# Attention products of a head pair in one visit of four key tiles, with the quantiser's levels placed anew

### Which function is being tuned?

```python
x = x + layernorm(attention(layernorm(x)))
x = x + layernorm(ffn(layernorm(x)))
# attention, per head:
scores = (q @ k.T) / sqrt(192)
attn = softmax(scores, axis=-1)
o = attn @ v                      # out = sum over heads of o @ Wo.T + bo
# ffn: each weight w in blocks of 64
normalized = w / absmax(block)
w = NF4_CODE[searchsorted(bounds, normalized)] * absmax(block)
out = (silu(x @ w1.T) * (x @ w2.T)) @ w3.T
```

### What was edited?

All four key tiles of a pair are multiplied in one visit at tau 6 of the next step; the visit at tau 1 and its remainder after the last step are gone. VectorE's eight quantiser levels are issued behind other tiles than before: none behind tiles 1 and 5, two behind tile 3, one behind tile 4, four behind tile 6, one behind tile 7.

```diff
@@ TensorE, step
                           (m["kv_hi"][:, tok], m["kv_lo"][:, tok])).then_inc(score_psum, 1)
-                    if tau == 1 and not (isinstance(n, int) and n < 2):
-                        attend(n - 2, u, 2)
-                        attend(n - 2, u, 3)
                     if not (first and tau < 4):
                         transposes(k - 4, (tau + 4) % 8)
                     if tau == 6 and not first:
-                        attend(n - 1, 1 - u, 0)
-                        attend(n - 1, 1 - u, 1)
+                        for j in range(TB):
+                            attend(n - 1, 1 - u, j)
@@ TensorE, after the last step
                 transposes(8 * (NP - 1) + tau, tau)
-            attend(NP - 2, 0, 2)
-            attend(NP - 2, 0, 3)
             turn_weights(0, 0)
@@ VectorE
-            LEVELS_AT = {1: (0,), 3: (1, 2), 4: (3,), 5: (4, 5), 6: (6,), 7: (7,)}
+            LEVELS_AT = {3: (0, 1), 4: (2,), 6: (3, 4, 5, 6), 7: (7,)}
```

### What did one profiled run look like?

One profiled execution on the slowest core, in us unless ns is written; L12 is line 12 of the kernel. 1 busy time (PEld: TensorE's weight loads), 2 busy tenths in 40 slices (PEclk: granted clock), 3 DMA queues, 4 the chain that ended last, 5 costly groups with the idle time before them and its releaser, 6 DMA issues.

```text
span 1569.2 us, 30011 instructions
## 1 busy us (share of the span) xinstructions
PE 1535.6 (98%) x7604; PEld 1086.8 (69%) x7604; DVE 1229.9 (78%) x3035; ACT 870.7 (55%) x1930; POOL 490.4 (31%) x598
## 2 busy tenths in 40 slices
PE   7989999999999999999999999999979999999997
PEld 6866666666666666666666666666648888878886
DVE  6899999999999999999999999999974552444413
ACT  3456666666666766666667666666633432222211
POOL 0154444444444444444444444444410000000000
PEclk9999999999999999999999999999989999999999
DMA  7332222222223222222222222222423201010000
GB/s 231 94 105 66 94 64 78 82 64 86 73 66 93 64 77 83 64 86 74 67 92 64 80 80 64 90 70 67 123 70 83 81 20 42 1 53 0 27 1 27
DMA packets 107920, 111.52 MB, mean 71 GB/s; under 512 B 36720, under 2 KB 79856, under 8 KB 107888
## 3 DMA queue, kind: packets, MB, share of 16 engines
q1 hardware_dynamic: 107600, 110.32, 23.0%
q10 hardware_dynamic: 288, 0.79, 0.2%
HBM read 63.81 MB, written 13.63 MB: 49 GB/s over the span
## 4 chain that ended last, share of the span: by engine, by line
PE 96%; DVE 3%; ACT 1%; issue 0%; DMA 0%; DVEq 0%; SPq 0%; ACTq 0%
PE banks L371 17%; PE banks L373 16%; PE banks L372 16%; PE banks L470 15%; PE banks L456 15%; PE banks L479 3%; PE banks L448 2%; PE banks L445 2%; PE banks L449 2%; PE banks L447 2%; PE banks L446 2%; PE banks L392 1%; PE banks L501 1%; PE banks L491 1%; PE banks L382 1%
## 5 line engine op out<-in xcount | busy, mean ns | idle before, releaser
L842 POOL TENSOR_TENSOR w_neg<-below,w_neg 128x256 f32<-128x256 f32 x396 | 351.7, 888 | 320.6 <-DVE below L917 315.2
L745 ACT ACTIVATE prob<-banks,negmax 128x512 f32<-128x512 f32 x512 | 355.6, 695 | 170.4 <-DVE negmax L1153 167.5
L726 ACT ACTIVATE prob_t<-banks 128x512 f32<-128x512 f32 x512 | 307.3, 601 | 165.2 <-PE banks L456 152.8
L1153 DVE TENSOR_REDUCE negmax<-banks 128x1 f32<-128x512 f32 x512 | 348.4, 681 | 7.1 <-PE banks L373 1.7
L456 PEld LDWEIGHTS banks<-ident,prob 128*128 128x128 f32 x2048 | 249.3, 140 | 114.1 <-issue 53.2
L456 PE MATMUL banks<-ident,prob 128*128 128x128 f32 x2048 | 310.1, 274 | 2.1 <-ACT prob_t L726 2.0
L470 PE MATMUL banks<-prob_t,c_now 128*64 128x512 f32 x1024 | 247.7, 605 | 0.0
L371 PE MATMUL banks<-kv_lo,qe_hi 128*128 (+1 forms) x512 | 242.9, 474 | 2.9 <-DVE qe_lo L875 2.9
L373 PE MATMUL banks<-kv_hi,qe_hi 128*128 (+1 forms) x512 | 202.2, 395 | 0.0
L372 PE MATMUL banks<-kv_hi,qe_lo 128*128 (+1 forms) x512 | 200.9, 392 | 0.0
L921 DVE TENSOR_TENSOR w_pos<-w_pos,above 128x256 f32<-128x256 f32 x462 | 190.9, 413 | 2.3
(11 more groups left out here) (123 smaller groups left out, 2214.9 us busy)
## 6 DMA issues: line engine op xcount, KB each, us to landing
m_now<-m_all SPq DMA_DIRECT2D x64, 512.0 KB, 3.0
inv_sum<-inv_row SPq DMA_DIRECT2D x128, 128.0 KB, 3.0
w_in<-w_ffn_dram SPq DMA_DIRECT2D x66, 128.0 KB, 2.8
dq<-w_out SPq DMA_DIRECT2D x66, 128.0 KB, 2.6
c_now<-c_rows SPq DMA_DIRECT2D x64, 128.0 KB, 2.5
dq_in<-dq SPq DMA_DIRECT2D x22, 256.0 KB, 2.8
wn_in<-wq_nope_dram SPq DMA_DIRECT2D x16, 256.0 KB, 2.6
wv_now<-wv_upT_dram SPq DMA_DIRECT2D x64, 64.0 KB, 2.0
```

Source lines behind the costliest of these rows:

```text
L726: act.activation(m["prob_t"][:, u, s, :, t * P:(t + 1) * P], bank(4 + tau % 2).rearrange("p (j q) -> p j q", j=TB), ACT.Copy).then_inc(pro ...
L745: act.activation(m["prob"][:, tau, :], bank(tau % 4), ACT.Exp, bias=m["negmax"][:, tau:tau + 1], accum_out=m["rowsum"][:, u, tau:tau + 1]) ...
L842: pool.tensor_tensor(m["w_neg"][:, :], m["below"][:, i, :], m["minus1"][:, :] if i == 0 else m["w_neg"][:, :], ALU.add).then_inc(pool_step, 1)
L1153: dve.tensor_reduce(m["negmax"][:, tau:tau + 1], bank(tau % 4), AX_X, ALU.max, negate=True).then_inc(max_done, 1)
```

### What were the times without the change?

| what | value |
|---|---|
| time, median of 3 runs | 1577.96 us (1577.94 to 1578.53) |
| the profiled execution's own time | 1571.02 us |
| its span | 1569.2 us |
| PE busy | 1535.6 us, 98% |
| DVE (VectorE) busy | 1229.9 us, 78% |
| ACT (ScalarE) busy | 870.7 us, 55% |
| POOL (GpSimd) busy | 490.4 us, 31% |
| granted clock of PE | 0.993 |
| chain that ended last | PE 96%, DVE 3%, ACT 1% |

### What happened to the run time?

The kernel now needs 3.0% more time.

| what | before | after |
|---|---|---|
| time, median of 5 runs | 1577.94 us (1574.11 to 1578.53) | 1620.44 us (1619.41 to 1635.23) |
| ratio after / before | | 1.030, 95% interval 1.0264 to 1.0335 |
| span of the profiled execution | 1569.2 us | 1633.4 us |
| one head pair in the loop | 16.51 us | 17.30 us |

A pair's length is taken from the first and last start of the normalisation in a stretch of some 890 us: (1096.1 - 204.6) / 54 before, (1089.0 - 206.9) / 51 after. Over 62 pairs 0.79 us makes 49 us, a little more than the 42.5 us between the medians; the profiled execution of before took 1571.02 us, 7 us less than its median, and from there to 1620.44 us it is 49 us. The profiled execution of after is the slowest of its five (the others took 1619 to 1621 us); in its first 140 us the granted clock was 0.88 against 0.99 before.

A forecast was written before the change was run, and what follows sets the result against it. TensorE was taken to bound the loop, with VectorE feeding one gate. The visit's saving, mostly handed back at qe_lo, plus 0.1 to 0.2 us from the levels netted about 0.1 us a pair: 1571 us, range 1555 to 1588 us.

The forecast's parts named there:

- What bounds the loop: In the loop over head pairs, 16.5 us a pair, TensorE sets the span, 98% busy; VectorE has room but feeds one gate.
- One visit saves 0.15 to 0.3 us a pair: In TensorE's attention products, entering and leaving once less per pair was claimed to save about 0.15 to 0.3 us.
- The saving is handed back at tile 4's gate: At tile 4's scores, VectorE's chain to qe_lo makes 6.1 to 6.4 us against 6.12 us, so TensorE mostly waits the saving away.
- The forecast's net of 0.1 us a pair: Over the whole loop, about 0.1 us less a pair, over 62 pairs some 7 us, giving 1571 us.
- The new places of the levels give back 0.1 to 0.2 us a pair: On VectorE, taking levels out of tiles 1 and 5 and an earlier qe_lo ahead of tile 0 return 0.1 to 0.2 us.
- The four levels behind tile 6, about 3 us, fit under the 3.6 us block: Behind tile 6, VectorE's four quantiser levels, about 3 us, were claimed to fit under TensorE's 3.6 us block of attention products.
- The way to a slower time: VectorE, late by four levels beside GpSimd, reaches tile 1's maximum 0.3 us late: 0.2 us a pair, 1590 us; slower chance 0.28.

### Why was the prediction wrong?

The forecast was 1571 us with a range of 1555 to 1588 us; the change took 1620.44 us against 1577.94 us. Main cause: four quantiser levels stand in a row behind tile 6, each releases an addition on GpSimd, and three of these additions run beside VectorE's next comparison (`above`), which then takes 0.82 us in place of 0.28 us. VectorE's row maxima come late, and TensorE waits for what follows them. With the levels' places changed alone the kernel took 1631.39 us; with the single visit alone 1575.75 us; with the whole change and GpSimd's four additions held until the levels were written, 1561.39 us.

- **What bounds the loop: TensorE, with VectorE feeding one gate.** Right for the kernel before (chain 96% PE). It didn't stay so: after the change the chain is 45% DVE (VectorE), and VectorE was busy for 283.9 us of a 300 us stretch of the loop, against 276.6 us before, though that stretch then held more pairs of the same instructions.
- **One visit saves 0.15 to 0.3 us a pair.** Right: with the single visit alone TensorE was busy for 16.3 us of a pair in the loop, against 16.5 us before, some 0.2 us less. In the rows the sixteen records take 3.58 us to the next score, where two blocks of eight took twice 1.86 us, 0.14 us more. The forecast read a row of six records as a shorter visit; in the trace that visit has eight, and the row shows the first six. Its 0.215 us a record holds all the same, since sixteen take 3.65 us and eight 1.94 us, 1.71 us more.
- **The saving is handed back at tile 4's gate, where TensorE waits for qe_lo.** Right. With the single visit alone TensorE waited 0.29 us there in each pair and the time was that of before, ratio 1.0016 (0.999 to 1.0042). From tile 1's scores to tile 4's it took 4.71 us (716.71 to 721.42), against 4.4 to 4.65 us in the forecast. The forecast's net of 0.1 us a pair over 62 pairs is 6 us, not 7; that is not what failed.
- **The new places of the levels give back 0.1 to 0.2 us a pair.** Right in kind only where GpSimd keeps out of the burst: with the single visit and the additions held the new places took 1561.39 us and the old 1579.97 us, 19 us or 0.3 us a pair, more than forecast (ratios to the kernel before beside each: 0.9898 and 1.0036). With the additions free the same move cost 45 us (1575.75 to 1620.44 us with one visit) or 53 us (1577.94 to 1631.39 us with two).
- **"The four levels behind tile 6, about 3 us, fit under the 3.6 us block."** This step failed: the term for the four levels was sized without GpSimd's additions. Four times 0.74 us is what a level takes when nothing meets it. The burst took 4.57 us, with three `above` instructions of 0.82 us in place of 0.28. It also started later than the block of attention products did, since qe_lo came first (block from 715.90, burst from 717.60); but with the additions held it started as late, took 2.96 us and ended 0.12 us after tile 7's scores, so the meeting is what broke the fit. With the additions free VectorE took tile 7's maximum 1.73 us after its scores were done and tile 1's 1.36 us after, and the normalisation and qe_lo behind that maximum held TensorE, 0.82 us for the normalisation alone. The trace of before already had one such `above` per pair, behind tile 3, where two levels follow each other (timeline of DVE before):

```profile
703.58 0.28 DVE L913 TENSOR_SCALAR above<-w_n 128x256 f32<-128x256 f32 x1
...
704.32 0.82 DVE L913 TENSOR_SCALAR above<-w_n 128x256 f32<-128x256 f32 x1
```

  It is a level that follows another at once that can pay. The change raised those from two per pair to four. Before, one of the two paid; after, the three of the burst did and the one behind tile 3 did not. VectorE's busy time grew by 71 us over 66 chunks of weights, 1.08 us each, which is two more such instructions.
- **The way to a slower time.** It was named: VectorE made late by four levels in a row beside GpSimd. Its size was not: tile 1's maximum 0.3 us late and 0.2 us a pair were assumed, and 1.36 us and 0.79 us were measured. The kernel before itself had that maximum 0.30 us behind its scores, so the change made it 1.06 us later. The 0.3 us was a margin taken without a row; an upper bound, three times the 0.54 us by which an `above` grows beside an addition, or 1.6 us, could have been read from the trace of before.

The Trainium skill, "SBUF — State Buffer", section "Who interferes with whom", says that VectorE and GpSimd share one pair of ports, that `tensor_scalar` in a mode that uses both of VectorE's pairs takes it for the whole instruction, and that whoever issues second is fully blocked. The trace of the changed kernel agrees in the burst: `above`, issued 0.09 us after an addition of 0.76 us began, ended 0.15 us after the addition's end. That `above` is in such a mode no run here shows, and two places in the traces don't fit that order; they stand in the last section.

### What carries over to other kernels?

Before instructions of VectorE are packed together, look at what each of them releases on GpSimd: if the follower starts while the next one is issued, price that next one also at its length beside the other engine, and look for that in the trace of before as a second mode of the same group (here 0.28 and 0.82 us). That is an upper bound: of two such places in the kernel before one paid. The mean of 370 ns hid it; minimum, median and maximum (268, 278 and 835 ns) show it. If the released work isn't urgent, hold it with a later semaphore count until the burst is over: one changed wait was worth 59 us here, and it turned a change that was 3% slower into one that was 1% faster.

### What did the runs show of the hardware?

- It isn't always VectorE that pays. In the kernel before, two GpSimd additions behind tile 5 took 2.33 us together and VectorE's instructions beside them kept their 0.28 and 0.41 us; this is the row, of POOL:

```profile
708.77 2.33 POOL L842 TENSOR_TENSOR w_neg<-below,w_neg 128x256 f32<-128x256 f32 x2 [0.57 <-DVE below L917]
```

  One of the two is recorded with 1.51 us, against 0.77 us elsewhere, so here it was GpSimd's instruction that was stretched; by which of VectorE's isn't shown. The `above` at 708.87 was issued 0.10 us after the addition, much as in the burst, and yet was not stretched. In the changed kernel the first addition of a chunk, recorded 0.10 us ahead of a sum of VectorE's (712.21 and 712.31), took 1.11 us where it takes 0.74 us in the kernel before, and the sum kept its 0.41 us. What decides who pays isn't shown here.
- A tiny instruction pays as well: the guard of 128x4 elements took 0.43 us at 724.67, where GpSimd's last product had started at 724.47, and 0.16 us in the pair after it, in which that product (started at 742.00) came 0.02 us behind the guard.
- A sum of two on-chip tensors of 128x256, 0.41 us alone, took 0.84 us beside the held additions, at 714.79 in the changed kernel with additions held, while the `above` just ahead of it (714.48) kept its 0.28 us.
